# Two expert stages: the table of tokens by slot built by TensorE matmuls of row and tile matches, not by indirect scatters

## What was changed

In both layers a slot number is split into its row within a tile (slot & 127) and the start of its tile. For each of the KT columns VectorE makes `at_tile` (128 x GT: token number where the tile matches, else 0), and `at_row` (128 x 128: 1 where the row matches) is made by VectorE in even columns and GpSimd in odd ones. TensorE adds the products over all columns in one PSUM bank, which is the transposed table, and VectorE casts it into `t.gidx`. Layer 1 does this in `route` too, before the shared expert; its scatters, the read-back and the special course of the four shared experts in `experts` are gone, so these run as the others do. The table in DRAM and its zeroing are gone.

```diff
@@ route @@
-        dslot = t.dslot if m.shared else s.sb("dslot", [P, KT], I32)
-        tokid = t.tokid if m.shared else s.sb("tokid", [P, NT])
-        zero = s.sb("zero", [P, P])
-        tab = s.sb("tab", [P, P])
+        tokid = s.sb("tokid", [P, NT])
+        iota_row, iota_tile = s.sb("iota_row", [P, P]), s.sb("iota_tile", [P, GT])
+        slot_i, row_i = s.sb("slot_i", [P, KT], I32), s.sb("row_i", [P, KT], I32)
+        row_of, tile_of = s.sb("row_of", [P, KT]), s.sb("tile_of", [P, KT])
+        at_row, at_tile = s.sb("at_row", [P, KT, P]), s.sb("at_tile", [P, KT, GT])
...
-            sp.wait_ge(consts, 2)
-            sp.dma_start(m.table.rearrange("(n p) o -> n (p o)", p=P), zero[0:GT, :]).then_inc(zeroed, 16)
...
-            if m.shared:
-                sp.wait_ge(zeroed, 16)
-            else:
-
-                sp.wait_ge(scattered, 16 * KT)
-                sp.dma_start(tab[0:GT, :], m.table.rearrange("(n p) o -> n (p o)", p=P)).then_inc(tab_in, 16)
-                sp.wait_ge(tab_in, 16)
...
-            if not m.shared:
-                pool.wait_ge(slots_ready, 1)
-                pool.wait_ge(zeroed, 16)
-                for c in range(KT):
-                    put_token(pool, t, m, dslot, tokid, c).then_inc(scattered, 16)
-                pool.wait_ge(scattered, 16 * KT)
+            pool.wait_ge(slots_ready, 1)
+            for c in range(1, KT, 2):
+                pool.tensor_scalar(at_row[:, c, :], iota_row[:], row_of[:, c:c + 1], None, ALU.is_equal).then_inc(rows_odd, 1)
...
-            if not m.shared:
-                pe.wait_ge(tab_in, 16)
-                pe.transpose(ps_tab[:, 0:GT], tab[0:GT, :], t.ident[0:GT, 0:GT]).then_inc(tab_tr, 1)
+            for c in range(KT):
+                pe.wait_ge(tiles_put, c + 1)
+                pe.wait_ge(rows_odd if c % 2 else rows_even, c // 2 + 1)
+                mm = pe.matmul(ps_tab[:, 0:GT], at_row[:, c, :], at_tile[:, c, :], start=c == 0, stop=c == KT - 1)
+            mm.then_inc(tab_made, 1)
...
-            link(dve.tensor_copy(dslot[:], slotf[:]))
+            link(dve.tensor_copy(slot_i[:], slotf[:]))
+            link(dve.tensor_scalar(row_i[:], slot_i[:], P - 1, None, ALU.bitwise_and))
+            link(dve.tensor_copy(row_of[:], row_i[:]))
             dve.sem_inc(slots_ready, 1)
+            link(dve.tensor_tensor(tile_of[:], slotf[:], row_of[:], ALU.subtract))
+            for c in range(KT):
+                dve.tensor_scalar(at_tile[:, c, :], iota_tile[:], tile_of[:, c:c + 1], tokid[:, c % NT:c % NT + 1],
+                                  ALU.is_equal, ALU.mult).then_inc(tiles_put, 1)
+                if c % 2 == 0:
+                    dve.tensor_scalar(at_row[:, c, :], iota_row[:], row_of[:, c:c + 1], None, ALU.is_equal).then_inc(rows_even, 1)
...
-            else:
-                dve.wait_ge(tab_tr, 1)
-                link(dve.tensor_copy(t.gidx[:, 0:GT], ps_tab[:, 0:GT]))
...
+            first = NT if m.shared else 0
+            dve.wait_ge(tab_made, 1)
+            link(dve.tensor_copy(t.gidx[:, first:first + GT], ps_tab[:, 0:GT]))
@@ experts @@
...
-            if m.shared:
-                for e in range(NSH):
-                    body((e, e // 2, e % 2), last=False, table=e - NSH)
-            with eng.Fori(NSH // 2 if m.shared else 0, NE // 2 - 1) as ep:
+            with eng.Fori(0, NE // 2 - 1) as ep:
                 body((ep * 2, ep, 0), last=False)
...
-            if m.shared:
-
-                for e in range(NSH):
-                    pool.wait_ge(idx_made, e + 1)
-                    pool.wait_ge(turned, e + 1)
-                    pool.tensor_tensor(turn[:, 1:2], turn[:, 0:1], turn[:, 0:1], ALU.add).then_inc(turned, 1)
-                    gather(e % 2)
-                    for c in range(max(e - 1, 0) * (KT // NSH), e * (KT // NSH) if e < NSH - 1 else KT):
-                        put_token(pool, t, m, t.dslot, t.tokid, c).then_inc(scattered, 16)
-            with pool.Fori(NSH // 2 if m.shared else 0, NE // 2) as ep:
+            with pool.Fori(0, NE // 2) as ep:
...
-            def body(expert, last, table=0):
-                gate_up(expert, not last and table != -1)
-                if table == -1:
-
-                    down(expert)
-                    pe.wait_ge(tab_in, 16)
-                    pe.transpose(ps_tr[1][:, 0:GT], tab[0:GT, :], t.ident[0:GT, 0:GT]).then_inc(tab_tr, 1)
-                    transposes(following(expert))
-                    return
+            def body(expert, last):
+                gate_up(expert, not last)
                 down(expert)
...
-                if table == -1:
-                    put(expert)
-                    dve.wait_ge(tab_tr, 1)
-                    dve.tensor_copy(t.gidx[:, NT:NT + GT], ps_tr[1][:, 0:GT]).then_inc(tab_put, 1)
-                    dve.wait_ge(tab_put, 1)
-                    stage_idx(e + 1, 1 - j)
-                    stage_idx(e + 2, j)
-                    low_x(following(expert))
-                    return
                 put(expert)
```

More of the change, by code:

```diff
@@ L770, in route @@
         ex_in, ex_made, q_ready, q_summed, slots_ready = (s.sem(n) for n in ("ex_in", "ex_made", "q_ready", "q_summed", "slots_ready"))
-        scattered, tab_in, tab_tr, zeroed = (s.sem(n) for n in ("scattered", "tab_in", "tab_tr", "zeroed"))
+        rows_even, rows_odd, tiles_put, tab_made = (s.sem(n) for n in ("rows_even", "rows_odd", "tiles_put", "tab_made"))
         block = s.block()
@@ L795, in _ @@
             pool.memset(t.gidx[:], 0).then_inc(consts, 1)
-            pool.memset(zero[:], 0.0).then_inc(consts, 1)
             pool.iota(iota_e[:], pattern=[[1, E]], base=0, channel_multiplier=0, allow_small_or_imprecise_dtypes=True).then_inc(consts, 1)
@@ L799, in _ @@
             pool.memset(tri[:], 1.0).then_inc(consts, 1)
-            pool.wait_ge(consts, 5)
+            pool.iota(iota_row[:], pattern=[[1, P]], base=0, channel_multiplier=0, allow_small_or_imprecise_dtypes=True).then_inc(consts, 1)
+            pool.iota(iota_tile[:], pattern=[[P, GT]], base=0, channel_multiplier=0, allow_small_or_imprecise_dtypes=True).then_inc(consts, 1)
+            pool.wait_ge(consts, 6)
             pool.affine_select(out=tri[:], in_=tri[:], compare_op=ALU.is_gt, fill=0.0, base=0,
                                pattern=[[1, P]], channel_multiplier=-1).then_inc(consts, 1)
-            if not m.shared:
-                pool.wait_ge(slots_ready, 1)
-                pool.wait_ge(zeroed, 16)
-                for c in range(KT):
-                    put_token(pool, t, m, dslot, tokid, c).then_inc(scattered, 16)
-                pool.wait_ge(scattered, 16 * KT)
+            pool.wait_ge(slots_ready, 1)
+            for c in range(1, KT, 2):
+                pool.tensor_scalar(at_row[:, c, :], iota_row[:], row_of[:, c:c + 1], None, ALU.is_equal).then_inc(rows_odd, 1)
         @block.tensor
@@ L827, in _ @@
             pe.wait_ge(q_ready, 1)
-            pe.wait_ge(consts, 6)
+            pe.wait_ge(consts, 7)
             pe.matmul(ps_tot[:, 0:F * E], t.ones[:], queue[:, 0:F, :].rearrange("p f e -> p (f e)"), start=True, stop=True).then_inc(q_summed, 1)
             pe.matmul(ps_rk[:, 0:F * E], tri[:], queue[:, 0:F, :].rearrange("p f e -> p (f e)"), start=True, stop=True).then_inc(q_summed, 1)
-            if not m.shared:
-                pe.wait_ge(tab_in, 16)
-                pe.transpose(ps_tab[:, 0:GT], tab[0:GT, :], t.ident[0:GT, 0:GT]).then_inc(tab_tr, 1)
+            for c in range(KT):
[3 more added lines that the diff above has]
+            mm.then_inc(tab_made, 1)
         @block.scalar
@@ L902, in _ @@
             dve.tensor_tensor(lg[:], lg[:], v8[:, :, 0:1].to_broadcast([P, NT, E]), ALU.subtract).then_inc(ex_in, 1)
-            dve.wait_ge(consts, 4)
+            dve.wait_ge(consts, 6)
             link(dve.tensor_tensor(masks[:], iota_e[:].rearrange("p (o e) -> p o e", o=1).to_broadcast([P, KT, E]),
@@ L988, in experts @@
     YR = min(CT, 4)
-    KT, GT = m.K * NT, m.E * m.cap // P
     with Scope(nc, f"ex{m.name}") as s:
@@ L1006, in experts @@
         turn, turned = s.sb("turn", [P, 2]), s.sem("turned")
-        tab = s.sb("tab", [P, P]) if m.shared else None
-        scattered, tab_in, tab_tr, tab_put = (s.sem(n) for n in ("scattered", "tab_in", "tab_tr", "tab_put"))
         w_in = [s.sem(f"w_in{j}") for j in range(2)]
@@ L1076, in body @@
                 store(e)
-            if m.shared:
-                for e in range(NSH):
-                    body((e, e // 2, e % 2), last=False, table=e - NSH)
-            with sp.Fori(NSH // 2 if m.shared else 0, NE // 2 - 1) as ep:
+            with sp.Fori(0, NE // 2 - 1) as ep:
                 for j in range(2):
@@ L1223, in body @@
                         split_weights(following(expert), range(KD, PIECES))
-                    if not last and table != -1:
+                    if not last:
                         high_x(following(expert), tiles_after(a))
-                if table == -1:
```

(9 more changed lines are left out.)

## The computation

```python
# layer 0 (E = 8, top 2, cap = int(1.25 * (N * 2 / E)) = 640)
onehot = jax.nn.one_hot(flat_idx, E, dtype=jnp.int32)
rank = (jnp.cumsum(onehot, axis=0) * onehot).sum(-1)
keep = rank <= cap
out_e = jnp.einsum('eni,ehi->enh', g * u, Wd)
...
# layer 1 (E = 32, top 4, C = 2 * N / E = 512)
buf = jnp.zeros((E, C, x.shape[1]), x.dtype).at[sorted_eid, pos].set(x[tok], mode='drop')
gu = jnp.einsum('ech,ehf->ecf', buf, w13)
g, u = jnp.split(gu, 2, axis=-1)
eo = jnp.einsum('eci,eih->ech', jax.nn.silu(g) * u, w2)
routed = jnp.zeros_like(x).at[tok].add(out_slots * flat_w[order][:, None])
shared = jax.nn.silu(x @ shared_gate_w) * (x @ shared_up_w) @ shared_down_w
out = residual + (routed + shared)
```

## Where the time went without the edit

| | before |
|---|---|
| median of 3 runs | 3447.31 us (3438.53 to 3448.03) |
| profiled execution | 3438.78 us, span 3437.1 us |
| PE busy | 2826.6 us (82%) |
| DVE busy | 1927.2 us (56%) |
| ACT busy | 1394.2 us (41%) |
| POOL busy | 1330.7 us (39%) |
| granted TensorE clock, mean | 0.908 of full speed |
| scatters into the table | 32 in layer 0, starts from 1392.3 to 1432.2 us; 64 in layer 1, starts from 2553.2 to 2648.7 us |

### Its profile

The page is one execution under the profiler, slowest core; times in us unless marked ns, Lnnn a source line. Parts: engine busy times, 40 slices in busy tenths (PEclk is TensorE's granted clock), DMA queues, the critical chain, the costliest instruction groups (busy, mean ns, idle before and its releaser), DMA issues. The chain is left out here.

```text
span 3437.1 us, 47006 instructions
## 1 busy us (share of the span) xinstructions
PE 2826.6 (82%) x16018; PEld 2276.5 (66%) x16018; DVE 1927.2 (56%) x3188; ACT 1394.2 (41%) x2695; POOL 1330.7 (39%) x1019
## 2 busy tenths in 40 slices
PE   5699999999999997099937898979556899999940
PEld 4488888888888887089834565647445777777730
DVE  2467667766766763155434645546643555555544
ACT  2466666656666652044303343434222333333310
POOL 0577767766777671412041000000037222222226
PEclk8799999999999997599968999989668999999975
DMA  9111111111111111144230000000124455555436
GB/s 377 64 52 56 42 52 58 50 53 58 50 53 44 45 38 62 50 144 152 86 114 34 3 0 3 0 3 0 54 81 145 168 183 200 172 193 191 177 128 197
DMA packets 112452, 311.84 MB, mean 91 GB/s; under 512 B 15077, under 2 KB 21173, under 8 KB 105397
## 3 DMA queue, kind: packets, MB, share of 16 engines
q1 hardware_dynamic: 86836, 236.48, 19.3%
q0 software_dynamic: 25472, 73.47, 6.9%
HBM read 235.31 MB, written 74.58 MB: 90 GB/s over the span
## 5 line engine op out<-in xcount | busy, mean ns | idle before, releaser
L377 POOL TENSOR_SCALAR la_prob<-la_prob,la_rsum 128x1024 f32<-128x1024 f32 x256 | 726.5, 2850 | 328.9 <-DVE la_rsum L637 328.6
L627 DVE TENSOR_TENSOR la_pt_l<-la_ps_t,la_pt_h 128x512 fp32r<-128x512 f32 x512 | 348.7, 686 | 129.4 <-ACT la_pt_h L541 125.4
L541 ACT CAST la_pt_h<-la_ps_t 128x512 fp32r<-128x512 f32 x512 | 296.3, 588 | 219.4 <-PE la_ps_t L460 219.4
L632 DVE TENSOR_REDUCE la_nmax<-la_ps_s 128x1 f32<-128x1024 f32 x256 | 306.7, 1219 | 99.8 <-PE la_ps_s L448 99.5
L548 ACT ACTIVATE la_prob<-la_ps_s,la_nmax 128x1024 f32<-128x1024 f32 x256 | 287.0, 1121 | 155.9 <-DVE la_nmax L632 147.6
L460 PE MATMUL la_ps_t<-all_ident,la_prob 128*128 128x128 f32 x2048 | 313.4, 276 | 23.8 <-DVE la_pt_l L627 20.7
L476 PE MATMUL la_ps_o<-la_pt_h,la_kv_h 128*128 128x256 f32 x1024 | 329.6, 322 | 1.1 <-DVE la_pt_l L627 0.8
L460 PEld LDWEIGHTS la_ps_t<-all_ident,la_prob 128*128 128x128 f32 x2048 | 238.7, 141 | 88.5 <-issue 40.9
L477 PE MATMUL la_ps_o<-la_pt_l,la_kv_h 128*128 128x256 f32 x1024 | 288.5, 282 | 0.0
L478 PE MATMUL la_ps_o<-la_pt_h,la_kv_l 128*128 128x256 f32 x1024 | 288.1, 281 | 0.0
L1115 POOL TENSOR_TENSOR ex_turn<-ex_turn 128x1 f32<-128x1 f32 x40 | 21.8, 545 | 561.8 <-DVE ex_idx L1234 561.8
(11 more groups left out here) (259 smaller groups left out, 7313.6 us busy)
## 6 DMA issues: line engine op xcount, KB each, us to landing
y<-ex_y SPq DMA_DIRECT2D x184, 256.0 KB, 2.1
ex_wgu<-in_wgu SPq DMA_DIRECT2D x36, 1024.0 KB, 5.3
la_mo<-out_weights SPq DMA_DIRECT2D x32, 1024.0 KB, 4.9
ex_wd<-in_wd SPq DMA_DIRECT2D x44, 512.0 KB, 7.5
la_rec<-pair_weights SPq DMA_DIRECT2D x32, 640.0 KB, 3.9
ex_wgu<-in_wgu SPq DMA_DIRECT2D x8, 1408.0 KB, 7.3
out_weights<-fold_mo SPq DMA_DIRECT2D x16, 512.0 KB, 4.4
xn<-rt_xn SPq DMA_DIRECT2D x32, 256.0 KB, 3.0
```

Source lines behind the costliest of these rows:

```text
L377: pool.tensor_scalar(prob[:, v % 2, a, d, :], prob[:, v % 2, a, d, :], rsum[:, n % 8:n % 8 + 1], None, ALU.mult).then_inc(normed, 1)
L541: act.copy(pt_h[:, n % RING, :], ps_t[m % 2][:]).then_inc(turn_high, 1)
L627: dve.tensor_tensor(pt_l[:, n % RING, :], ps_t[m % 2][:], pt_h[:, n % RING, :].bitcast(F32), ALU.subtract).then_inc(turn_low, 1)
L632: dve.tensor_reduce(nmax[:, n % 8:n % 8 + 1], ps_s[a][:], AX.X, ALU.max, negate=True).then_inc(maxed, 1)
```

## On the chip

The kernel now needs 1.6% less time.

The kernel took 3392.01 us after the change (median of 4 runs, 3389.5 to 3393.4) against 3447.41 us before (4 runs, 3438.53 to 3448.03): a ratio of 0.9844, 95% interval 0.9827 to 0.9862, so 1.4 to 1.7% faster. The interval of the ratio, 48 to 60 us of 3447 us, holds them at its near end, as the profiled execution before was near the lower end of its runs.

What follows compares the result with a forecast made beforehand. The prediction took TensorE's matmuls at 0.43 us to bound the table build, in layer 1 VectorE's matches if the clock rose. Terms: 3447 - 38 (layer 0) - 9 (layer 1) = 3400 us; likeliest 3398, range 3382 to 3412 us.

Steps and rivals of the forecast that it cites:

- layer 0 gains about 38 us: Layer 0, slots to experts: three short VectorE steps and 32 matmuls, some 16 us with ends, replace scatters and the table's return.
- TensorE sets the pace: Layer 0 table build: 32 matmuls at 0.43 us make 14 us; matches cost less, 0.1 to 0.2 us each on VectorE.
- the build costs 28 us of routing: Layer 1 routing: 64 columns at 0.43 us, low clock; if the clock rises, VectorE bounds it at some 20 us.
- the experts of layer 1 gain 37 us: Layer 1: three shared experts take 59 instead of 94.3 us, gaining 35 us; expert 4 without a pause, some 2 us more.
- the restart of the fifth after its pause: Layer 1, expert 4 counted from 0: no longer starts after a pause, 22.5 instead of 19.7 us, some 2 us gained.
- the excess: Layer 1, expert 1 to expert 4: 94.3 us for three experts, where a later expert takes 19.7 us.
- layer 1 gains about 9 us net: Layer 1 as a whole: gains on the experts (35 and some 2 us) against 28 us of matches and matmuls in routing.
- The way to slower: Both layers: 1.3 instead of 0.45 us per column; layer 0 gains only 11 us, total 3482 us; chance of slower 0.02.
- The sum: Whole kernel: 3447 - 38 - 9 = 3400 us, with 3398 us put as likeliest.

## Review

### Why the prediction was right, and which terms were off

The main cause of the measured gain is the table of layer 0: from its slots to its table the kernel took 55.0 us before and 15.6 us after, 39.3 of the 49.4 us between the two profiled executions. With that layer alone changed the kernel took 3402.47 us against 3445.04 us (ratio 0.9877), with layer 1 alone changed 3435.26 us (0.9968), and the whole change gave 3392.01 us against 3447.41 us (0.9844).

- **Forecast: layer 0 gains about 38 us, since nothing hides the way from the slots to the table.** Right: the stretch from slots to table went from 55.0 to 15.6 us, 39.3 us less. Before, 32 scatters left GpSimd at 1.28 us each (41 us), and then the last had to land and the table to be read back, while VectorE stood idle for 53.8 us. With layer 0 alone changed the stretch was again 15.6 us.
- **Forecast: there TensorE sets the pace, 32 matmuls at 0.43 us.** Right: 13.85 us for 32, at a clock of 0.50 (1.2 GHz), and the weight loads were busy for 13.73 us of it. The 0.43 us came from router matmuls of layer 1, and the clock of 0.53 beside it from another stretch, in layer 0; the matmuls' own stretch stood at 0.50. VectorE's 48 matches took 0.206 us each, at the upper end of the 0.1 to 0.2 us estimated, and VectorE then waited 3.92 us for TensorE. With all matches on VectorE the stretch took 15.6 us, the same. The page "TensorE: Matmul & The Clock Gate" of the Trainium skill, section "Back-to-back issue gap", says that in a stream of weight loads and matmuls both set the spacing. This trace agrees for a short moving operand: 40 columns, and the loads nearly fill the time.
- **Forecast: in layer 1 the build costs 28 us of routing.** It cost 23.7 us. This was the mis-sized term. The prediction took the low clock for the likeliest and 20 us as the bound if it rose. The granted clock was 0.50 in the first four microseconds of the build, in which TensorE was busy for 3.87 us, and 0.99 (2.4 GHz) in the next four. At the high clock TensorE no longer set the pace. VectorE did, at 0.355 us per column (0.71 us for the three matches of two columns) and not at the 0.3 us that was estimated. With a fourth match per two columns on VectorE, and none on GpSimd, the stretch from slots to table grew by 6.3 us, and alone VectorE needed 0.226 us per match, so its own 96 matches account for 21.7 of the 22.7 us that they took: VectorE is the limit, and GpSimd beside it adds about 1 us.
- **Forecast: the experts of layer 1 gain 37 us.** They gained 34.6 us (from 766.3 to 731.7 us). The term had two parts, counted against the pace of later experts, 19.7 us: 35 us for the second to the fourth shared expert and 2 us for the restart of the fifth after its pause. Both came out: from the start of the second to that of the fifth expert TensorE took 94.3 us before and 58.9 us after, 35.4 us less, and from there to the sixth 21.5 and 19.7 us, 1.8 us less. (The forecast read 22.5 us for the last, from a start on TensorE to a turn of GpSimd.) What the forecast left out is the first shared expert. It ran at the high clock before and at the low one at first after (first matmul 0.47 and 0.79 us, 19.7 and 22.2 us to the second expert), which took 2.5 us back. That loss is not shown to come from the change: with layer 0 alone changed, where layer 1 has its old code, the first expert also started at the low clock (0.77 us, 21.7 us to the second).
- **Forecast: the excess is gathers behind scatters, the wait for the table, and gathers that start only after it.** Right, and the parts were measured by putting them back: indices of the fifth and sixth expert staged only at the end of the fourth shared expert, 17.9 us; the scatters between the gathers, 10.6 us. What remains, 6.5 us, was not run by itself; it holds TensorE's wait of 7.07 us for the table's read-back in the trace of before, and restarts at another clock level that partly cancel. That the shared experts now run in a loop and not written out gives nothing: 731.3 us written out, 731.7 us in the loop.
- **Forecast: layer 1 gains about 9 us net.** It gained 34.6 - 23.7 = 10.9 us in the trace, 10.6 us in the run with layer 1 alone. The two errors, 2 us too much gain on the experts and 4 us too much cost in the build, partly cancelled, and that was luck.
- **The way to slower: matches and waits at 1.3 us per column because VectorE and GpSimd hold each other up.** It did not happen: in layer 1 a column took 0.355 us, and VectorE needed 0.236 us per match beside GpSimd and 0.226 us alone.
- **The sum.** The terms add up to 3400 us, and 3398 us was named as likeliest without a term for the 2 us; that is 6 us above the 3392.01 us measured. Between the two profiled executions the time fell by 49.3 us, next to the 47 us of the sum; the medians lie 55 us apart. The executions of the kernel before lay between 3438.5 and 3451.9 us over all comparisons, so the rest is within their spread and has no cause in the change that these runs show.

### What to carry to other kernels

A chain of small indirect scatters is priced by its issue on GpSimd, here 1.28 us for each 128 numbers, and by what has to wait for its end. Where the indices are already in SBUF, a table of some thousand entries can be summed by TensorE from two matches for each column of 128 entries, here at 0.36 to 0.43 us per column. Work that looks hidden behind other stages is not free: the scatters between the gathers cost 10.6 us, most of it by delaying one gather, and indices that came one expert late cost 17.9 us. Price the removed part and the part moved onto the path separately, for each stage: the same change was worth 39 us where nothing overlapped the scatters and 11 us where most of them had been overlapped.

### What the runs showed of the hardware

- The same matmul loop ran at different clocks. In layer 0, with 40 moving columns, TensorE was busy for all of 13.85 us, its weight loads for 13.73 us of them, and the clock stayed at 0.50. In layer 1, with 128 moving columns, it was busy for 3.87 of 4 us at 0.50 and was granted 0.99 in the next 4 us. What made the difference no run here shows. At the high clock the matmuls waited for VectorE and the gain was small: the forecast of 28 us became 23.7 us.
- The clock level at which the same work starts differs between executions. Layer 1's first shared expert, with the same code, started at a granted clock of 1.00 in the kernel before (after TensorE had waited 26.3 us for a gather) and at 0.50 with layer 0 alone changed (after 27.3 us); from there to the second expert it was 19.7 and 21.7 us. A part of a stretch that is measured in one execution carries such an error of some 2 us.
- GpSimd's match of the same 128 x 128 elements took 0.64 us on average in layer 0 and 0.73 us in layer 1. The two engines kept one pace: two columns took VectorE 0.615 us in layer 0 and 0.71 us in layer 1, and GpSimd's one match per two columns started 0.62 us and 0.71 us after the one before. Without GpSimd VectorE's row match was shorter too, 284 instead of 318 ns. "GPSIMD Engine Reference" of the Trainium skill, section "Specifications", says that the SBUF interfaces of GpSimd are shared with VectorE, with contention when VectorE uses a mode with two ports or two SBUF inputs. The trace agrees with contention; which of the two it is, and how GpSimd would run alone, no run here shows.
